# Cross-attention with gate on one core: halves made in another order, and the second x issued ahead of the first value rows

### What does this kernel compute?

```python
qp = q @ Wq + bq;  kp = k @ Wk + bk;  vp = v @ Wv + bv          # k = v = ctx
w = softmax(einsum('bqd,bkd->bqk', qp, kp) / sqrt(512))
x = einsum('bqk,bkd->bqd', w, vp)
gate = concatenate((qp, x)) @ Wg + bg
out = x * mask * sigmoid(gate) + q
```

### Which lines change?

SyncE, last turn of its value loop: it waits for the first x to be split, issues the second x, then the first batch's value rows, and only then the store of value tile 9; the store of tile 9's vg part now goes ahead of the second batch's value rows. TensorE: ten warm-up matmuls instead of twelve; the products of `g` go product by product over the four banks, each waiting for the half that it reads; the first `mt` waits for ctxT chunk by chunk. ScalarE and VectorE: the halves of all ctxT chunks ahead of the copies of `wqg`. ScalarE and GpSimd: value tile 0 is split ahead of the last `mt` and ahead of GpSimd's part of `wg2`.

```diff
--- before.py
+++ after.py
@@ -277,13 +277,13 @@
                     sync.wait_ge(vg_stored[i], 16 * ((tiles + 1 - i) // 2))
 
             for k in range(KT):
-                store_v(k)
                 if k == KT - 1:
+                    sync.wait_ge(xT_lo, C)
+                    load_xT(1)
                     sync.wait_ge(job_done, J["v", KT - 1] + 1)
                     wait_stored(2)
                     load_vext(0)
-                    sync.wait_ge(xT_lo, C)
-                    load_xT(1)
+                store_v(k)
                 if k >= 1:
                     store_vg(k - 1)
                 if k == 4:
@@ -296,8 +296,8 @@
                     load_rows(0, 0)
                 if k == 7:
                     load_rows(0, 1)
+            store_vg(KT - 1)
             load_vext(1)
-            store_vg(KT - 1)
             sync.wait_ge(dots_made, DOT["sb", 11] + 1)
             for h in range(T // 2):
                 load_rows(1, h)
@@ -335,15 +335,20 @@
 
 
             pe.wait_ge(zeros_made, 1)
-            for _ in range(12):
+            for _ in range(10):
                 pe.matmul(turn_ps[:, :], zeros[:, 0:P], zeros[:, :], start=True, stop=True)
             for c in range(C):
-                pe.wait_ge(qk_lo, 2 * c + 2)
-                for cc in range(C):
-                    last = products(bank[bank_of(J["g", cc])][:, :], lambda s, c: wkT[:, s, c, cc * P:(cc + 1) * P],
-                                    lambda s, c: wqT[:, s, c, :], (c,))
-                    if c == C - 1:
-                        last.then_inc(job_done, 1)
+
+                for n, (s, m) in enumerate(PRODUCTS):
+                    if n == 0:
+                        pe.wait_ge(qk_hi, 2 * c + 2)
+                    else:
+                        pe.wait_ge(qk_lo, 2 * c + n)
+                    for cc in range(C):
+                        last = pe.matmul(bank[bank_of(J["g", cc])][:, :], wkT[:, s, c, cc * P:(cc + 1) * P], wqT[:, m, c, :],
+                                         start=(c == 0 and n == 0), stop=(c == C - 1 and n == 2))
+                        if c == C - 1 and n == 2:
+                            last.then_inc(job_done, 1)
             for k in range(C):
                 ps = ps_of(("wqg", k))
                 for c in range(C):
@@ -358,7 +363,6 @@
                     pe.wait_ge(wv_lo, C)
                 products(ps[0:n, :], lambda s, c: ctxT[:, s, c, k * P:k * P + n], lambda s, c: wv[:, s, c, :]).then_inc(job_done, 1)
 
-            pe.wait_ge(ctxT_lo, C)
             for m in range(MB * C):
                 k = m % C
                 if m == MB * C - 1:
@@ -366,8 +370,12 @@
                 ps = ps_of(("mt", m))
                 if m == 0:
                     pe.wait_ge(job_drained, J["g", C - 1] + 1)
-                products(ps[:, 0:MCOLS], lambda s, c: g_s[:, s, c, k * P:(k + 1) * P],
-                         lambda s, c: ctxT[:, s, c, mcols(m)]).then_inc(job_done, 1)
+                for c in range(C):
+                    if m == 0:
+                        pe.wait_ge(ctxT_lo, c + 1)
+                    last = products(ps[:, 0:MCOLS], lambda s, c: g_s[:, s, c, k * P:(k + 1) * P],
+                                    lambda s, c: ctxT[:, s, c, mcols(m)], (c,))
+                last.then_inc(job_done, 1)
 
             def turn_v(k):
                 n = KROWS[k]
@@ -504,10 +512,20 @@
             for c in range(C):
                 act.wait_ge(ctxT_in[c], 16)
                 hi(ctxT[:, HI, c], ctxT_raw[:, c], ctxT_hi)
+            for c in range(C):
                 job_hi_of(("wqg", c), wqg[:, HI, c], bank[bank_of(J["wqg", c])][:, :])
             act.wait_ge(dots_made, DOT["wqbk", C - 1] + 1)
+            def v_hi_of(k):
+                n = KROWS[k]
+                act.wait_ge(job_drained, J["v", k] + 1)
+                if k >= 2:
+                    act.wait_ge(v_stored[k % 2], 16 * (k // 2))
+                hi(v_st[k % 2][0:n, HI, 0:D], v_f[0:n, :], v_hi)
+
             for m in range(MB * C):
                 k = m % C
+                if m == MB * C - 1:
+                    v_hi_of(0)
                 act.wait_ge(job_done, J["mt", m] + 1)
                 act.activation(mt[:, HI, k, mcols(m)], bank[bank_of(J["mt", m])][:, 0:MCOLS], ACT.Identity,
                                bias=wqbk_c[:, k:k + 1]).then_inc(job_hi, 1)
@@ -528,12 +546,8 @@
             for k in range(KT + 1):
                 if k >= 2:
                     vT_hi_of(k - 1)
-                if k < KT:
-                    n = KROWS[k]
-                    act.wait_ge(job_drained, J["v", k] + 1)
-                    if k >= 2:
-                        act.wait_ge(v_stored[k % 2], 16 * (k // 2))
-                    hi(v_st[k % 2][0:n, HI, 0:D], v_f[0:n, :], v_hi)
+                if 1 <= k < KT:
+                    v_hi_of(k)
                 if k == 7:
                     act.wait_ge(dots_made, DOT["sb", 15] + 1)
                     for i in range(2):
@@ -775,14 +790,18 @@
             for c in range(C):
                 pool.wait_ge(wv_hi, c + 1)
                 lo(wv[:, LO, c], wv_raw[:, c], wv[:, HI, c], wv_lo)
+            def v_lo_of(k):
+                n = KROWS[k]
+                pool.wait_ge(v_hi, k + 1)
+                lo(v_st[k % 2][0:n, LO, 0:D], v_f[0:n, :], v_st[k % 2][0:n, HI, 0:D], v_lo)
+
+            v_lo_of(0)
             for c in range(1, C, 2):
                 pool.wait_ge(wg2_hi, c + 1)
                 lo(wg2[:, LO, c], wg2_raw[:, c], wg2[:, HI, c], wg2_lo[1])
             for k in range(KT + 1):
-                if k < KT:
-                    n = KROWS[k]
-                    pool.wait_ge(v_hi, k + 1)
-                    lo(v_st[k % 2][0:n, LO, 0:D], v_f[0:n, :], v_st[k % 2][0:n, HI, 0:D], v_lo)
+                if 1 <= k < KT:
+                    v_lo_of(k)
                 if k in (7, 8):
                     xT_lo_of(0, range((k - 7) * C // 2, (k - 6) * C // 2))
                 if k >= 1:
```

### Where does the old version spend its time?

How to read it: one execution, slowest core, us unless ns; L and a number is a source line. 1 busy time by engine, 2 the same in 40 slices (tenths; PEclk the granted TensorE clock), 3 DMA queues, 4 the chain that set the end, 5 groups by cost and what they waited for, 6 DMA issues and landing times.

```text
span 427.9 us, 5238 instructions
## 1 busy us (share of the span) xinstructions
PE 413.0 (97%) x1876; PEld 328.7 (77%) x1876; DVE 228.9 (53%) x404; ACT 144.9 (34%) x251; POOL 123.9 (29%) x96
## 2 busy tenths in 40 slices
PE   8999998999997699999999999999999999999996
PEld 4879986888775487877878778787777878778784
DVE  4686556555560465464555636465464554736453
ACT  5554242234222142332414424142332414424121
POOL 0004115445824050522505134050532505134000
PEclk9999998999999799999999999999999999999999
DMA  8975433368599467759586785958759586685412
GB/s 276 392 271 222 142 86 147 149 215 281 197 254 286 151 209 260 205 206 283 192 264 196 226 241 205 283 191 251 197 215 291 187 256 201 222 245 201 164 51 98
DMA packets 42934, 92.11 MB, mean 215 GB/s; under 512 B 4780, under 2 KB 4780, under 8 KB 42268
## 3 DMA queue, kind: packets, MB, share of 16 engines
q1 hardware_dynamic: 42332, 90.72, 64.7%
q10 hardware_dynamic: 576, 1.05, 0.7%
HBM read 64.75 MB, written 27.00 MB: 214 GB/s over the span
## 4 chain that ended last, share of the span: by engine, by line
PE 84%; DMA 4%; SPq 3%; POOL 2%; ACT 2%; DVE 2%; issue 2%; ACTq 0%; DVEq 0%
PE bank L424 40%; PE bank L325 27%; PE bank L454 3%; PE bank L455 3%; PE bank L448 3%; PE bank L447 3%; DMA v_dram<-v_st 3%; PE bank L436 2%; POOL v_st L764 1%; DMA wqT_raw<-in_wqT 1%; PE bank L395 1%; POOL wg L764 1%; POOL xT L764 1%; SPq L271 1%; PE bank L377 1%
## 5 line engine op out<-in xcount | busy, mean ns | idle before, releaser
L424 PE MATMUL bank<-wqg,xT 128*128 128x512 f32 x768 | 194.3, 399 | 0.0
L424 PEld LDWEIGHTS bank<-wqg,xT 128*128 128x128 f32 x768 | 143.7, 190 | 31.0
L764 POOL TENSOR_TENSOR xT<-x_raw,xT 128x512 fp32r<-128x512 f32 x64 | 87.1, 1388 | 187.8 <-ACT xT L487 187.8
L727 DVE SCALAR_TENSOR_TENSOR prod_sb<-tanh_sb,bank 128x512 f32<-128x512 f32 x64 | 43.9, 686 | 82.9 <-ACT tanh_sb L571 82.9
L571 ACT ACTIVATE tanh_sb<-bank 128x512 f32<-128x512 f32 x64 | 38.2, 598 | 127.6 <-PE bank L448 119.4
L738 DVE SCALAR_TENSOR_TENSOR out_sb<-prod_sb,half_mask,x_rows 128x512 f32<-128x512 f32 x64 | 54.5, 851 | 1.7
L325 PE MATMUL bank<-xT,mt 128*77 128x512 f32 x192 | 47.1, 394 | 1.7 <-POOL xT L764 1.7
L325 PEld LDWEIGHTS bank<-xT,mt 128*77 128x77 f32 x192 | 27.8, 146 | 17.7 <-POOL xT L764 2.1
L487 ACT ACTIVATE xT<-x_raw 128x512 fp32r<-128x512 f32 x64 | 35.3, 622 | 4.0 <-DMA x_raw<-in_xT 4.0
L325 PE MATMUL bank<-wv,ctxT 128*128 128x512 f32 (+1 forms) x120 | 31.8, 416 | 0.0
L325 PE MATMUL bank<-wg,vT 128*128 128x512 f32 (+1 forms) x120 | 29.6, 393 | 0.0
(11 more groups left out here) (73 smaller groups left out, 362.9 us busy)
## 6 DMA issues: line engine op xcount, KB each, us to landing
x_raw<-in_xT SPq DMA_DIRECT2D x64, 256.0 KB, 10.1
x_rows<-in_x SPq DMA_DIRECT2D x32, 512.0 KB, 5.4
out_y<-out_sb SPq DMA_DIRECT2D x64, 256.0 KB, 3.8
v_ext<-v_dram SPq DMA_DIRECT2D x32, 308.0 KB
v_dram<-v_st SPq DMA_DIRECT2D x18, 512.0 KB, 3.2
v_ext<-v_dram SPq DMA_DIRECT2D x16, 180.0 KB
ctxT_raw<-in_ctxT SPq DMA_DIRECT2D x4, 624.0 KB, 10.5
ctx_rows<-in_ctx SPq DMA_DIRECT2D x4, 616.0 KB
```

The lines of the kernel that those rows point to most:

```text
L424: pe.matmul(gate_ps[n % 3][:, :], xT[b % 2][:, s, c, q], wqg[:, m, c, :], start=(c == 0 and (s, m) == PRODUCTS[0]), stop=False)
L727: dve.scalar_tensor_tensor(prod_sb[:, n % 2, :], tanh_sb[:, n % 2, :], 1.0, attn_ps[n % 2][:, :], ALU.add, ALU.mult).then_inc(prod_made, 1)
L764: pool.tensor_tensor(dst, src, f32(hi_), ALU.subtract).then_inc(made, 1)
```

### How long did it take before?

| what | value |
|---|---|
| time, median of 3 (lowest to highest) | 429.19 us (427.93 to 429.38) |
| the profiled execution: its time, its span | 429.65 us, 427.9 us |
| TensorE busy | 413.0 us, 97% |
| VectorE, ScalarE, GpSimd busy | 53%, 34%, 29% |
| granted TensorE clock, 60 to 70 us, 70 to 80 us | 0.93, 0.90 |
| granted TensorE clock, 140 to 150 us | 0.68 |
| DMA share, 110 to 120, 120 to 130, 130 to 140 us | 0.69, 0.96, 0.81 |
| TensorE idle waiting for wkT's low half (to 7.07 us), for ctxT's (to 29.71 us) | 0.6 us, 0.6 us |
| one warm-up matmul to the next | 0.43 us |
| x_raw from issue to landing, median | 10.1 us |
| one low half of x on GpSimd, mean | 1.39 us |

### What happened to the run time?

Faster: a run takes 2.7% less time than it did.

| what | before | changed |
|---|---|---|
| time, median (lowest to highest) | 428.81 us (427.93 to 429.38) | 417.32 us (416.83 to 417.86) |
| ratio, 95% interval | | 0.9734, 0.9712 to 0.9757 |
| the profiled execution: its time, its span | 429.65 us, 427.9 us | 417.38 us, 415.6 us |
| its mean granted TensorE clock | 0.987 | 0.998 |

The median of before is now over one more run. The change takes 11.5 us off the median. The profiled execution of before, at a mean clock of 0.987, took longer than any of the four runs behind the median, so the two profiled ones differ by 12.3 us.

The account below looks back on a forecast made before the run. TensorE, busy 97% of the span, was the bound, with only gaps and slow stretches before 152 us winnable; 0.8 + 0.6 + 3.3 + 1.1 + 1.2 + 3.8 + 3.0 = 13.8 us, to 415.4, set at 416, range 413.5 to 421.5.

Parts of the forecast that it names:

- The wait for prod_sb and the clock behind it, 3.8 + 3.0 us: Loop's end: value tile 9's store lands within 5 us, so 3.8 us wait and 3.0 us half clock go.
- x, 1.2 us of 1.7: Loop's end: of TensorE's 1.7 us wait for xT some 0.5 stay for GpSimd's low halves; 1.2 us won.
- v_ext, 1.1 us: Loop's end: TensorE's 1.1 us wait for v_ext goes too.
- x ahead of v_ext: Loop's end: x issued first may bring a short wait; a little taken off, 415.4 to 416 us.
- The value loop, 3.3 us: Tile 0's split ahead of wg2 work removes 1.6 us v_f wait and slow stretch behind; with transposes, 3.3 us.
- The beginning, 0.8 + 0.6 us: Start: products needing only high halves, two warm-ups less, 0.8 us; ctxT halves before wqg copy, 0.6 us wait gone.
- The risk named in the prediction: Start: fewer warm-ups leave first 24 products at half clock, +4.8 us; part of the 432 us case, slower 0.02.
- the 0.6 that the prediction held back: Whole sum: forecast set at 416 instead of 415.4 us, for a possible short wait from x ahead of v_ext.

### Why was the prediction right, and where a step of it missed?

The main cause of the measured 11.5 us is the order in which SyncE issues around the end of the value loop. The new order alone, on the kernel before, took 8.0 us off (428.18 to 420.16 us); taken out of the changed kernel it cost 7.5 us (417.32 to 424.78). The largest part is one swap: value tile 9's vg store ahead of the second batch's value rows. With that swap alone undone the kernel took 422.77 us, 5.5 us more. The first tanh writes over the buffer of that store, so the store's landing released it.

**The wait for prod_sb and the clock behind it, 3.8 + 3.0 us.** The prediction held that the first tanh waits for that store, which stood behind x and the second value rows, and that TensorE's stall and the half clock would go with it. In the two profiled executions 6.8 us went there. The store was said to land within 5 us; it took 7.4. That did not matter: ScalarE still waited 3.0 us for it, and TensorE not at all. The 3.0 us of clock were booked from one execution and are not a fixed price: with the old sync order put back into the changed kernel the half clock behind the same stall cost 1.7 us, and with the store alone put back 1.6.

**x, 1.2 us of 1.7.** Half a microsecond was held back for GpSimd's four low halves of the second x. All 1.7 us went, 1.8 with what stood around it. GpSimd took 5.0 us for them and was done at 130.66, and the scores began at 131.50. Without the v_ext wait of 1.1 us ahead of them they would have begun at 130.4, so by estimate 0.3 us of wait was hidden behind the step that missed.

**v_ext, 1.1 us: missed.** The prediction booked this wait as gone in its sum, although it named x ahead of v_ext as a risk. It stayed at 1.1 us: TensorE came 4 us earlier, the rows only 3.5 us of issue earlier (116.80 against 120.34 for the last of them), as they now stand behind 1 MB of x. With the rows put ahead of x the wait vanished, and x came 0.8 us late instead; the time was 417.76 us, no gain.

**The value loop, 3.3 us: missed by more than half.** This is the step that failed most. Splitting value tile 0 earlier was to take away the 1.6 us wait for v_f and the half clock behind it. The wait shrank to 0.3 and left a new one of 0.3 for vT. And the half clock was booked in full from one execution. It comes in some executions only: with the old order of the split and the new order of issue twelve products behind the same wait took 3.04 us, not 4.59. From the transposes of tile 0 to those of tile 2 the old order costs 1.3 us at full clock (14.7 against 13.4) and 2.3 at half clock (15.7). The term is worth 1.3 us in the medians too (417.32 to 418.65, with the old order put back).

**The beginning, 0.8 + 0.6 us.** The first product starts at 6.18 instead of 7.07 us, 0.9 earlier, and the first `mt` at 28.09 instead of 29.71 us, 0.7 more. The risk named in the prediction was that two warm-up matmuls less leave the first 24 products at half clock, for 4.8 us. It came in part in one execution. In four of the five profiled executions with ten warm-ups the first 48 products took 11.18 to 11.22 us, 0.23 each, as with twelve; in the fifth, the one of 421.21 us with tile 0's split put back, they took 13.12, 1.9 us more. Two executions that were not profiled lie 1 to 2 us above the others of their kernel at no lower a mean clock (426.76 beside 424.19 to 424.82 us with the old sync order put back, 424.27 beside 422.26 to 423.20 with the store alone put back) and may be of the same kind. None of the four runs of the changed kernel stands out so, and no run took the warm-ups alone, so that they are the cause is not shown.

Sum of the steps in the two profiled executions: 0.9 + 0.7 + 2.4 up to tile 2, then 1.8 and 6.8, make 12.6 us, and 12.3 are left in the span. The medians give 11.5, since the execution of before that was profiled had a mean clock of 0.987 and 429.65 us. Beside the experiments the kernel before took 426.67 us in a run with a mean clock of 1.000 and 429.48 in one with 0.987. The predicted 416.0 us was 1.3 us too low. The two misses make more than that: 1.1 us for v_ext and 2.0 for the value loop. Against them stand 0.6 more at x, 0.2 more at the beginning, the 0.6 that the prediction held back, and a median of before that came out 0.4 lower. That the forecast came so close is thus in part errors that cancel.

Why the store landed late at all was not in the prediction. It was put down to its place in the queue; that is only a part of it. With 19 of the value rows loaded as 16 and 3, and every order as before, the kernel took 422.02 us instead of 428.18. The row of the kernel before that tells it is the window from 139 to 143.1 us: a DMA share of 0.07 at 27 GB/s, as much as one engine of 16. The Trainium skill, in DMA: Bandwidth & Descriptors, section "Why a DMA increments its semaphore by 16 and not by 1", says that a copy runs on the largest number of engines up to 16 that divides the slowest dimension of both sides, which for 19 rows is one. The share of 0.07 and the 6.2 us of that run agree with it. What remains open is what holds SyncE for 2 us in the issue of a transfer; the holds vanished with the split, but no run took them alone.

### What carries over to other kernels?

Where a late store releases a buffer, look at what stands ahead of it in the queue and for how many engines that is shaped: two swapped lines gave 5.5 us, and splitting 19 rows into 16 and 3 gave 6.2 us without any new order. The DMA share just before a landing helps to tell which it is: here 0.07, about 1/16, where one engine's load held it, and 0.92 once that load was spread. Half clock behind a short wait came in some executions only; take its price from several executions, not from the one that was profiled, and look at their first products too, as a loss of 1.9 us there left the granted clock at 1.00. And a wait that goes uncovers the next: count what else must arrive at that point before booking it whole.

### What did the runs show of the hardware that was not expected?

- TensorE's clock fell behind a wait of 1.6 us in some executions and not in others with the same wait. In the profiled execution of before it was granted 0.66 from 68 to 73 us:

```profile
68.00:73.00 5.00, 5.00 (x18) 4.00 (x18) 3.04 (x7) 1.59 (x3) 2.84 (x2) 0.66 0.56 217
```

and in the kernel before with the new sync order 1.00 over the same stretch:

```profile
68.00:73.00 5.00, 4.68 (x23) 3.56 (x22) 3.78 (x9) 1.70 (x4) 2.85 (x2) 1.00 0.60 234
```

- At the start of one execution the first 48 products took 13.12 us instead of 11.2, while the granted clock of the first 10 us reads 1.00.
- A DMA queue can be nearly idle for 4 us (0.07, 27 GB/s) while the transfer that everything waits for has not landed.
- Issuing a transfer mostly held SyncE 0.3 to 0.8 us; behind about 3 MB issued within 6.2 us two of them took 1.80 and 2.10 us, and all later issues moved with them. With the 19 rows split the same issues took 0.3 us.
